# A memset and a drain on GpSimd behind each indirect gather of a graph layer and an attention layer

## The edit

A buffer `spacer` of 128 partitions by 256 float32 columns is added. Nothing else uses it. Behind each gather of the aggregations and each gather of the attention's edge rows, POOL clears the buffer and drains.

```diff
@@ -131,6 +131,7 @@
         row16 = sb("row16", [P, 5, HE])
         wg_sb = sb("wg_sb", [P, KD, HE])
         gates = sb("gates", [P, NB, NE])
+        spacer = sb("spacer", [P, 2 * P])
 
         node0 = sb("first_node", [P, NB])
         s_held = ctx.enter_context(nc.semaphore("held"))
@@ -881,6 +882,8 @@
                                 out=ring[:, r % 2, k], out_offset=None, in_=table,
                                 in_offset=bass.IndirectOffsetOnAxis(ap=stage4[r][:, k:k + 1], axis=0),
                             ).then_inc(s_row[r % 2][k // Q], 16)
+                            nc.gpsimd.memset(spacer[:], 0.0)
+                            pool.drain()
                     halves(pool, gather)
 
                 @block.tensor
```

## The program it belongs to

```python
def _gcn_layer(x, src, dst, norm, W, b, n_nodes):
    h = x @ W
    msg = h[src] * norm[:, None]
    return jax.ops.segment_sum(msg, dst, num_segments=n_nodes) + b

# attention scores of the router, over edge_index (2, 131072) plus self loops
h = (x_flat @ W_gat).reshape(M, HEADS, NUM_EXPERTS)          # 4 heads x 4 experts
e = jax.nn.leaky_relu(a_src[src] + a_dst[dst], negative_slope=0.2)
ee = jnp.exp(e - segment_max(e, dst)[dst])
alpha = ee / (segment_sum(ee, dst)[dst] + 1e-16)
agg = segment_sum(h[src] * alpha[:, :, None], dst) + b_gat
# scores -> layernorm -> mean over heads -> top 2 -> softmax -> gates g
for ei in range(NUM_EXPERTS):
    hh = jax.nn.gelu(x @ W1[ei] + b1[ei], approximate=False)
    out = out + g[..., None] * (hh @ W2[ei] + b2[ei])
```

## Baseline

| | |
|---|---|
| median of 3 runs | 9923.72 us (9920.1 to 9924.72) |
| the profiled execution | 9931.92 us, span 9930.2 us |
| busy share of the span | PE 59%, DVE 44%, ACT 6%, POOL 59% |
| mean granted TensorE clock | 0.798 of full speed |
| POOL gathers, aggregations (L880) | 4992, busy 4719.7 us |
| POOL gathers, attention (L1259) | 1024, busy 986.9 us |

### Profiler output for the unedited kernel

The page is one execution under the profiler, slowest core; times in us unless marked ns, Lnnn a source line. Parts: engine busy times, 40 slices in busy tenths (PEclk is TensorE's granted clock), DMA queues, the critical chain, the costliest instruction groups (busy, mean ns, idle before and its releaser), DMA issues. The chain is left out here.

```text
span 9930.2 us, 84006 instructions
## 1 busy us (share of the span) xinstructions
PE 5905.3 (59%) x21395; PEld 4478.1 (45%) x21395; DVE 4408.2 (44%) x8298; ACT 634.8 (6%) x1582; POOL 5900.0 (59%) x6231
## 2 busy tenths in 40 slices
PE   7193155555555755555555755555555888899810
PEld 6072133333333533333333533333334877788710
DVE  7773544444444544444444544444444601211227
ACT  0000000000000300000000200000000222222200
POOL 0000277777777377777777377777776077777630
PEclk9997577777777877777777877777777799999965
DMA  0000433333333333333333333333333432222218
GB/s 18 7 3 7 134 105 105 105 105 105 105 105 105 103 105 105 105 105 105 105 105 103 105 105 105 105 105 105 105 105 103 145 78 58 62 59 59 61 20 311
DMA packets 508514, 929.50 MB, mean 94 GB/s; under 512 B 129320, under 2 KB 333224, under 8 KB 507296
## 3 DMA queue, kind: packets, MB, share of 16 engines
q0 software_dynamic: 278752, 668.73, 24.6%
q1 hardware_dynamic: 228400, 245.46, 7.6%
q10 hardware_dynamic: 1296, 14.68, 0.4%
HBM read 783.91 MB, written 144.52 MB: 93 GB/s over the span
## 5 line engine op out<-in xcount | busy, mean ns | idle before, releaser
L898 PE MATMUL ps<-work,onehot 128*128 128x256 f32 x9984 | 3549.4, 518 | 3039.1 <-DMA work<-feature_table,stage 1634.9
L898 PEld LDWEIGHTS ps<-work,onehot 128*128 128x128 f32 x9984 | 2450.4, 257 | 4137.0 <-issue 1722.3
L880 POOL DMA_INDIRECT work<-feature_table,stage x2496 | 2360.2, 946 | 2170.6 <-ACT rec_stage L864 1411.1
L926 DVE TENSOR_TENSOR acc<-acc,ps 128x256 f32 x4992 | 2102.5, 421 | 3328.7 <-PEq L902 2831.5
L880 POOL DMA_INDIRECT work<-feature_table,rec_stage x2496 | 2359.5, 945 | 760.3 <-issue 758.7
L1259 POOL DMA_INDIRECT acc<-attention_table,idx x1024 | 986.9, 964 | 335.7 <-issue 335.7
L1312 PE MATMUL ps<-work 128*128 128x256 f32 x3136 | 717.5, 385 | 130.7 <-ACT work L1357 130.7
L913 DVE TENSOR_TENSOR onehot<-ps,dloc 128x2048 f32<-128x2048 f32 x312 | 714.8, 2292 | 146.9 <-DVE acc L926 135.5
L1322 PE MATMUL ps<-work,onehot 128*128 128x256 f32 x3136 | 703.4, 380 | 40.9 <-DMA work<-x_normed_t 40.9
L1312 PEld LDWEIGHTS ps<-work 128*128 128x128 f32 x3136 | 606.9, 194 | 218.4 <-ACT work L1357 133.5
L1391 DVE TENSOR_TENSOR acc<-ps,work 128x512 f32<-128x512 f32 x196 | 135.6, 692 | 1253.1 <-PE ps L1312 1186.9
(11 more groups left out here) (274 smaller groups left out, 2051.4 us busy)
## 6 DMA issues: line engine op xcount, KB each, us to landing
expert_rows<-acc SPq DMA_DIRECT2D x196, 256.0 KB, 2.2
work<-expert_rows SPq DMA_DIRECT2D x49, 1024.0 KB, 7.8
work<-feature_table,stage POOLq DMA_INDIRECT x2496, 2.7
work<-feature_table,rec_stage POOLq DMA_INDIRECT x2496, 2.7
feature_table<-acc SPq DMA_DIRECT2D x98, 256.0 KB, 2.1
acc<-attention_table,idx POOLq DMA_INDIRECT x1024
feature_table<-acc SPq DMA_DIRECT2D x7, 1792.0 KB, 6.7
x_after_gnn<-acc SPq DMA_DIRECT2D x49, 256.0 KB, 2.2
```

Source lines behind the costliest of these rows:

```text
L880: nc.gpsimd.indirect_dma_start(out=ring[:, r % 2, k], out_offset=None, in_=table, in_offset=bass.IndirectOffsetOnAxis(ap=stage4[r][:, k:k ...
L898: nc.tensor.matmul(ps[:, 2 * (q % 2) + (k % Q) // 2, (k % 2) * D:(k % 2 + 1) * D], onehot[:, r % 2, k], ring[:, r % 2, k], start=True, sto ...
L926: nc.vector.tensor_tensor(acc[:, at], acc[:, at], ps[:, 2 * (q % 2) + (k % Q) // 2, (k % 2) * D:(k % 2 + 1) * D], ALU.add).then_inc(s_add, 1)
```

## On the chip

Run time went up by 136.4%.

The changed kernel takes 23463.19 us (median of 10 runs) against 9923.4 us before (10 runs): the ratio is 2.364, with a 95% interval of 2.362 to 2.367. That is +13540 us, 2.25 us for each of the 6016 gathers that got a memset and a drain.

The account below looks back on a forecast made before the run. POOL was taken to set the pace of the aggregations, each gather costing 0.36 us more: +1797 us there and +294 us in the attention, +2091 us in sum, giving 12015 us, range 11450 to 12750 us.

Parts of the forecast that it names:

- POOL sets the pace of the aggregations: Aggregations: gathers start every 1.25 us and anything added behind each shows in full; 4992 x 0.36 = +1797 us.
- The attention hides about 75 us: Attention: POOL runs beside the experts, so about 75 us of delay is hidden; 1024 x 0.36 - 75 = +294 us.
- The memset of 256 columns takes 0.30 us: Behind each gather: about 0.83 ns a column, estimated from memsets of 128 columns (194 ns) and one column (88 ns).
- The drain costs 0.06 us: Behind each memset: the drain only keeps the next gather from starting behind a running memset; 0.06 us, 0.30 us issue stays.
- The way to no change: Between gathers: memset hidden in the 0.30 us gap, drain returns at once; about 9930 us; within 0.2% given 2%.
- The way to a longer time: Behind each gather: drain or restart of 0.15 us, or slowed memset; 0.45 to 0.5 us per gather, 12500 to 12860 us.

## Afterwards

### Why the prediction was wrong

The forecast was 12015 us, +2091 us; the changed kernel took 23463 us, +13540 us.

**The cause.** A drain on POOL behind an indirect gather doesn't return before that gather's rows have landed, and the next gather can't be issued before. Gathers that had overlapped, one start each 1.25 us while each took 2.7 us to land (in the aggregations), now go one at a time: one each 3.55 us in the aggregations and 3.3 us in the attention. With the memset taken out and the drain kept the kernel took 23478 us against 23463 us with both; with the drain taken out and the memset kept it took 11022 us. So the drain carries all of the +13540 us: the memset, which costs 1091 us where it stands alone, disappears in the drain's wait, and with the drain kept a memset of 1024 columns in place of 256 changed the time by 0.3%.

**That it waits for the landing** rests on these measurements. With a wait on each gather's own completion and one semaphore increment in place of memset and drain, the aggregations' gathers stayed 3.5 to 3.6 us apart (23071 us in all, with the attention's gathers held by the wait alone). In the attention the same pair gave 3.33 us per gather, the drain 3.30 us. With rows of 256 bytes in place of 1 KB in the aggregations, as many of them and the drain kept, the landing came 0.3 us sooner and the period fell by 0.30 us. And with memset and drain behind every fourth gather only, the other gathers kept their 1.25 us and each drain cost 2.5 us in the aggregations and 2.1 us in the attention (13546 us in all): it is paid once per drain, and not by each gather.

The period is the landing (median 2.8 us, or 2.4 us in the attention) and about 0.75 us until the next gather starts; the attention's mean of 3.3 us lies above its median of 3.18 us. Most of these 0.75 us come as soon as something stands in the queue between the landing and the next gather: in the attention a wait on the gather itself gave 2.75 us, with a semaphore increment between the two 3.33 us. It is no fixed price of each such instruction. At the start of each 16 gathers two waits and two increments more stand there, and the next gather comes 0.28 us later than elsewhere (median 3.82 against 3.54 us); in the kernel before, where POOL is not held back, they add nothing to the 1.25 us. What signal the drain looks at was not seen; only that it moves with the landing.

The Trainium skill, "DMA: Bandwidth & Descriptors", section "Anatomy of one DMA — SWDGE (gpsimd) path", puts one transfer of this path at about 2.0 us fixed and bytes over 436 GB/s, most of the fixed part being the receipt of the write. As an estimate that is 2.3 us for 128 rows of 1 KB and 2.1 us for 256-byte rows. The trace has the same shape, mostly fixed, and is larger: 2.8 and 2.5 us.

**Point by point.**

- *POOL sets the pace of the aggregations, so what is added behind a gather shows in full.* Right, though what was added is not what was forecast: +2.32 us per gather made +11564 us in those stages, while PE and DVE waited.
- *The attention hides about 75 us, as its last gather ends that much before the work on the experts does, and the rest shows.* Right: the gathers there took 2054 us longer, and 11564 + 2054 - 75 = 13543 us is the measured +13540 us.
- *The memset of 256 columns takes 0.30 us.* Close: 0.325 us. It was then added to an unchanged gap of 0.30 us, the 0.30 us of issue that stood between two gathers. Alone it adds 0.20 us, since the gap falls to 0.17 us, and beside the drain it adds nothing.
- *The drain costs 0.06 us, of the order of the smallest memset.* This step failed, and it carries the miss: memset and drain, put at 0.30 + 0.06 = 0.36 us per gather, cost 2.32 us in the aggregations and 2.01 us in the attention. The forecast had taken the drain for one that waits for the memset ahead of it. But it stands behind a gather as well, and the 0.95 us that the profile shows as the gather are not all of it: in the kernel before, the profile's list of transfers had 2.7 us from the issue of an aggregation gather to its landing. A bound was there to be read: if the drain waited for everything outstanding, 2.7 us and more in place of 1.25 us, at least 1.45 us for each of the 4992 aggregation gathers, 7200 us and above.
- *The way to no change: the memset runs inside the gap of 0.30 us and the drain returns at once.* Partly real for the memset (0.13 of its 0.33 us), and of no weight beside the drain, which doesn't return at once.
- *The way to a longer time: a drain or a restart of 0.15 us, or a memset slowed by DVE's traffic.* It looked at the right instruction with a price some 15 times too small; the memset was not slowed (325 ns with the drain, 328 ns alone). The lower end of its times is also added up wrong: 0.45 us per gather makes 12556 us by the forecast's own sum, not 12500.

The Trainium skill, "Perfetto Trace Analysis", section "DMA Instruction — SWDGE (GPSIMD)", says that the profiled end of such an instruction is that of writing the descriptors and not of moving the data. The trace agrees: the gather is 0.95 us, its landing 2.7 us behind its start in the kernel before, 2.8 us in the changed one.

### What to carry to other kernels

Before POOL is given a drain behind a gather, reckon from the time between issue and landing, not from the busy time of the instructions ahead of the drain: here the landing of 2.8 us and 0.75 us more made 3.55 us per gather in place of 1.25. These small gathers lived from their overlap, and a wait for completion between two of them gave it up, whether it was a drain or a wait on the gather's semaphore (23071 us). Drains on other engines, or behind other kinds of transfers, were not tried. If POOL must be held back, a drain behind every fourth gather cost 3626 us where one behind each cost 13540 us, and a memset without a drain 1091 us.

### What the runs showed of the hardware that was not expected

- A memset on POOL starts at once behind a gather (0.00 us), while a gather starts 0.30 us behind a gather and 0.17 us behind a memset. A memset is thus cheaper between gathers than its own 0.33 us.
- Behind a wait that has held POOL back, one semaphore increment ahead of the next gather costs 0.58 us: 2.75 us per gather became 3.33 us. Where POOL isn't held back, waits already met and increments cost nothing that the rows show: gathers stay 1.25 us apart across the two waits and two increments at the start of each 16. Why the first instruction is so much dearer is open.
- The granted TensorE clock of the aggregations fell, though PE had no less to do. The windows of the aggregations, before and then changed (PE, PEld, DVE, ACT and POOL busy, then PEclk, DMA share, GB/s):

```profile
1200.00:7500.00 6300.00, 3653.59 (x10844) 2562.43 (x10843) 2896.98 (x5530) 205.27 (x597) 4571.28 (x4836) 0.78 0.36 105
```

```profile
1200.00:18500.00 17300.00, 4644.89 (x10733) 3200.28 (x10734) 2875.65 (x5467) 204.59 (x594) 6101.23 (x9558) 0.57 0.13 38
```

PE was busy 58% of the first stretch, at 0.78 of full speed, and 27% of the second, at 0.57; 0.5 is the lower of its two levels of 1.2 and 2.4 GHz. A matmul of 256 columns took 644 ns on average against 518. It cost no time that the profile shows: POOL's idle time in these stages names no wait for PE, and PE waited for rows all the same.
